# Value rows of two attention layers: narrow fp32 matmuls and ScalarE copies into a zeroed buffer

## The diff under test

Each chunk's value rows are now projected directly: for every chunk and head m one float32 matmul of the chunk's 32 input columns with the head's 32 weight columns writes 32 partitions and 32 columns of one bank. ScalarE copies the bank's four partition groups into the head's columns of `vx`, whose other columns were zeroed once by GpSimd. `rep`, the split into parts, the mask multiplications and the window layer's separate value projection go. Since the zeros must stay, the quantizer's scratch moves out of both buffers. ScalarE waits once for each zeroed buffer, ahead of its first steps.

```diff
-        qn, qg = (quarter(2)[:, k * 2 * I4:(k + 1) * 2 * I4] for k in range(2))
+        qn, qg = (quarter(0)[:, k * 2 * I4:(k + 1) * 2 * I4] for k in range(2))
+        hn, hg = (hh_nat[:, 1, :, :].rearrange("p k n -> p (k n)")[:, k * 2 * I4:(k + 1) * 2 * I4] for k in range(2))
...
+        def own_head(vx, m):
+            return vx[m * C:(m + 1) * C, :, :].rearrange("p c (r m e) -> p (c r) m e", r=R, m=M)[:, :, m, :]
+        def of_head(ps, m):
+            return ps[m * C:(m + 1) * C, :].rearrange("p (c e) -> p c e", e=HD)
...
             pool.wait_ge(zeroed, 2)
+            pool.wait_ge(wq_step, 10)
+            nc.gpsimd.memset(vx_a[:, :, :], 0.0).then_inc(vx_zero, 1)
             first_half(STEPS, 0, late=False)
+            pool.wait_ge(w_turned, HH_TURNED)
+            nc.gpsimd.memset(vx_w[:, :, :], 0.0).then_inc(vx_zero, 1)
             first_half(STEPS, 0, late=True)
...
-            act.activation(rep[:, :, :], const("rep").rearrange("p (u n) -> p u n", n=P), ACT.Copy)
...
-                    act.activation(v_a[0][:, 2 * n:2 * n + 2, :], v_of(bank[KV_BANK[n]]), ACT.Copy).then_inc(a["vhia"], 1)
...
+            def a_values(j):
+                act.wait_ge(p["vxa"], j + 1)
+                for m in range(M):
+                    act.activation(own_head(vx_a, m), of_head(bank[VA_BANK], m), ACT.Copy).then_inc(a["vxa"], 1)
...
-            def b_proj(i):
-                act.wait_ge(p["vw"], i + 1)
-                act.activation(v_w[0], bank[7][:, :].rearrange("p (t n) -> p t n", t=NT), ACT.Copy).then_inc(a["vw"], 1)
+            def b_values(i):
+                act.wait_ge(p["vxw"], i + 1)
+                for m in range(M):
+                    act.activation(own_head(vx_w, m), of_head(bank[VW_BANK], m), ACT.Copy).then_inc(a["vxw"], 1)
...
+            act.wait_ge(vx_zero, 1)
             first_half(STEPS, 0, late=False)
             turn_copies(EARLY_TURNS, len(turns))
+            act.wait_ge(vx_zero, 2)
             first_half(STEPS, 0, late=True)
...
-                    dve.tensor_tensor(of_tiles(vx_a, u), by_tile(bank[u]),
-                                      const("headsel").unsqueeze(1).to_broadcast([P, NT, P]), ALU.mult).then_inc(v["vxa"], 1)
...
-            def values(bank_, u, val):
-                for part in range(2):
-                    last = pe.matmul(bank_[:, :], rep[:, u, :], val[part].rearrange("p t n -> p (t n)"),
-                                     start=(part == 0), stop=(part == 1))
+            def values(bank_, xT, wv):
+                for c in range(NC):
+                    for m in range(M):
+                        last = pe.matmul(bank_[m * C:(m + 1) * C, c * C:(c + 1) * C].rearrange("p (r e) -> p r e", e=HD), xT[:, c * C:(c + 1) * C],
+                                         wv.rearrange("p (r m e) -> p r m e", r=R, m=M)[:, :, m, :], start=True, stop=True)
...
-                for t in range(NT):
-                    last = pe.matmul(bank[7][:, t * P:(t + 1) * P], xT_w[:, t * P:(t + 1) * P], a1_T[:, 2, :],
-                                     start=True, stop=True)
-                last.then_inc(p["vw"], 1)
...
             def b_max(i, t):
                 if t == 0:
                     pe.wait_ge(a["qxw"], R * i + R)
                     pe.wait_ge(v["kxw"], i + 1)
-                    pe.wait_ge(v["vxw"], NT * i + NT)
+                    pe.wait_ge(a["vxw"], M * i + M)
```

More of the change, by code:

```diff
@@ L42 @@
 for _name, _n in [("ident", P), ("cos", NT * HD), ("sin", NT * HD), ("causal", C), ("headsel", P),
-                  ("tril", P), ("rep", CT * P), ("row_head", M), ("row_group", R),
+                  ("tril", P), ("row_head", M), ("row_group", R),
                   ("max_rows", P), ("win", 2 * C)]:
@@ L65, in constant_table @@
     t["tril"] = (p[:, None] // HD == p[None, :] // HD) & (p[None, :] % HD <= p[:, None] % HD)
-    rep = (p[:, None, None] == np.arange(CT)[None, :, None] * C + j[None, None, :])
-    t["rep"] = rep.reshape(P, -1)
     t["row_head"] = he_m[:, None] == np.arange(M)
@@ L99, in build @@
         max_bf = sb("max_bf", [P, P], BF16)
-        rep = sb("rep", [P, CT, P], F32R)
         a0_T = sb("a0_T", [P, 4, P])
@@ L188, in build @@
         hid_f = [sb(f"hid_f{k}", [P, 2, NK, L], F32R) for k in range(2)]
-        v_a, v_w = ([hid_f[0][:, 0, 2 * k + part, :].rearrange("p (t n) -> p t n", t=NT) for part in range(2)] for k in range(2))
+        hn, hg = (hh_nat[:, 1, :, :].rearrange("p k n -> p (k n)")[:, k * 2 * I4:(k + 1) * 2 * I4] for k in range(2))
         hid2_f = quarter(0).rearrange("p (k n) -> p k n", k=NK)
@@ L211, in build @@
             "xqT", "gu", "hqT", "z2",
-            "xTw", "qk", "vw", "vxw", "qkT", "max", "maxT", "scw", "yw", "zw",
+            "xTw", "qk", "vxw", "qkT", "max", "maxT", "scw", "yw", "zw",
             "xTf", "gf", "h1", "h2", "zf")}
@@ L216, in build @@
             "xTa", "qxa", "kxa", "kva", "ya", "xqT", "silu", "hqT",
-            "xTw", "vw", "qxw", "maxT", "exp", "vhia", "xTf", "silu_f", "gelu1", "gelu2", "hi")}
+            "xTw", "vxa", "vxw", "qxw", "maxT", "exp", "xTf", "silu_f", "gelu1", "gelu2", "hi")}
         v = {n: sem("v_" + n) for n in (
-            "sta", "vxa", "sca", "qx", "hid4", "qh", "rope", "vxw", "kxw", "max", "split", "rden", "yw", "xlo", "h0", "lo", "vloa", "vlow", "z3")}
+            "sta", "sca", "qx", "hid4", "qh", "rope", "kxw", "max", "split", "rden", "yw", "xlo", "h0", "lo", "z3")}
         g_centred = sem("g_centred")
         g_lo = sem("g_lo")
+        vx_zero = sem("vx_zero")
         l_step = [sem(f"l_step{k}") for k in range(4)]
@@ L243, in build @@
         EARLY_TURNS = 2
+        HH_TURNED = 5 + 2 * NK
         F4_TURN = len(turns) - 3
@@ L256, in build @@
         KV_BANK = (3, 0)
-        def v_of(ps):
-            return ps[:, :].rearrange("p (t n) -> p t n", t=2)[:, :, P:2 * P]
+        def own_head(vx, m):
+            return vx[m * C:(m + 1) * C, :, :].rearrange("p c (r m e) -> p (c r) m e", r=R, m=M)[:, :, m, :]
+        def of_head(ps, m):
+            return ps[m * C:(m + 1) * C, :].rearrange("p (c e) -> p c e", e=HD)
         GATE_BANK, UP_BANK, TURNH_BANK = (3, 1), (0, 2), (3, 0, 1, 2)
         HIDDEN_BANK = ((1, 2, 5, 6), (4, 7, 5, 6))
-        VALUES_BANK, MAX_BANK, TURNM_BANK, PROB_BANK, SUM_BANK, FFN_BANK = (4, 7, 5, 6), (5, 6, 4, 7), (4, 7, 5, 6), (4, 7), (5, 6), (5, 6, 4, 7)
+        VW_BANK, VA_BANK, TURNQK_BANK, MAX_BANK, TURNM_BANK, PROB_BANK, SUM_BANK, FFN_BANK = 4, 0, (7, 5), (5, 6, 4, 7), (4, 7, 5, 6), (4, 7), (5, 6), (5, 6, 4, 7)
         ORDER = [
@@ L464, in b_turnqk @@
                 for r in range(R):
-                    act.activation(qx_w[:, :, r, :], by_chunk(bank[VALUES_BANK[0]]), ACT.Copy,
+                    act.activation(qx_w[:, :, r, :], by_chunk(bank[TURNQK_BANK[0]]), ACT.Copy,
                                    scale=const("row_group")[:, r:r + 1]).then_inc(a["qxw"], 1)
@@ L511, in c_hidden @@
                     high(i, NK + o, 1, o)
-            STEPS = {"a_turn": a_turn, "a_proj": a_proj, "a_y": a_y, "a_turnq": a_turnq, "a_gate": a_gate, "a_turnh": a_turnh,
-                     "b_turn": b_turn, "b_proj": b_proj, "b_turnqk": b_turnqk, "b_turnm": b_turnm, "b_prob": b_prob,
+            STEPS = {"a_turn": a_turn, "a_proj": a_proj, "a_values": a_values, "a_y": a_y, "a_turnq": a_turnq, "a_gate": a_gate, "a_turnh": a_turnh,
+                     "b_turn": b_turn, "b_values": b_values, "b_turnqk": b_turnqk, "b_turnm": b_turnm, "b_prob": b_prob,
                      "c_turn": c_turn, "c_gate": c_gate, "c_hidden": c_hidden}
+            act.wait_ge(vx_zero, 1)
             first_half(STEPS, 0, late=False)
             turn_copies(EARLY_TURNS, len(turns))
+            act.wait_ge(vx_zero, 2)
             first_half(STEPS, 0, late=True)
@@ L607, in norm_rows @@
                 last.then_inc(l_step[k], 1)
-            def of_tiles(vx, u):
-                return vx[:, u::CT, :]
             def by_tile(ps):
                 return ps[:, :].rearrange("p (t n) -> p t n", t=NT)
[L616 to L620, removed]
             def a_state(j):
@@ L633, in a_state @@
                                        ALU.mult, ALU.add).then_inc(v["sta"], 1)
-            def a_values(j):
-                for u in range(CT):
-                    dve.wait_ge(p["vxa"], CT * j + u + 1)
-                    dve.tensor_tensor(of_tiles(vx_a, u), by_tile(bank[u]),
-                                      const("headsel").unsqueeze(1).to_broadcast([P, NT, P]), ALU.mult).then_inc(v["vxa"], 1)
             def a_scores(j):
@@ L667, in a_quanth @@
                          hid4[:, 2 * half:2 * half + 2, :].rearrange("p t (n k) -> p (t n) k", k=QB),
-                         2 * I4 // QB, qn, qg, qt, q_amax, q_sc, q_inv, split=2)
+                         2 * I4 // QB, hn, hg, qt, q_amax, q_sc, q_inv, split=2)
             def a_norm2(j):
@@ L678, in b_proj @@
                 for n in range(2):
-                    if n == 1:
-                        dve.wait_ge(a["vw"], i + 1)
```

(25 more changed lines are left out.)

## The program it belongs to

```python
Q, K, V = (X @ W.T).reshape(B, L, 16, 8)            # layer 0: linear attention, no softmax
KVc = cumsum(einsum('blhd,blhe->blhde', K, V), axis=1)
Y = einsum('blhd,blhde->blhe', Q, KVc)
Y = einsum('hed,blhd->blhe', Lm @ Lm.T, Y) ; x = layernorm(x + Y @ Wc.T)
x = layernorm(x + fp4_linear(silu(fp4_linear(x, w_gate)) * fp4_linear(x, w_up), w_down))
q, k, v = split(x @ w_attn.T)                       # layer 1: window of 64, rotary q and k
x = layernorm(x + softmax(q k^T / sqrt(8), causal and within 64) v @ w_proj.T)
h = silu(w1 x) * (w2 x); h = gelu(h1 h); h = gelu(h2 h); x = layernorm(x + w3 h)
```

## The kernel as it stood

| What | us |
|---|---|
| median of three runs | 969.93 |
| span of the profiled execution | 967.8 |
| TensorE (PE) busy | 844.9 |
| VectorE (DVE) busy | 595.6 |
| ScalarE (ACT) busy | 347.7 |
| GpSimd (POOL) busy | 109.9 |
| VectorE's four masks of the window layer in one element, line 702 | 2.47 |

### Profiler output for the unedited kernel

The page is one execution under the profiler, slowest core; times in us unless marked ns, Lnnn a source line. Parts: engine busy times, 40 slices in busy tenths (PEclk is TensorE's granted clock), DMA queues, the critical chain, the costliest instruction groups (busy, mean ns, idle before and its releaser), DMA issues.

```text
span 967.8 us, 21516 instructions
## 1 busy us (share of the span) xinstructions
PE 844.9 (87%) x8979; PEld 606.5 (63%) x8979; DVE 595.6 (62%) x1241; ACT 347.7 (36%) x601; POOL 109.9 (11%) x137
## 2 busy tenths in 40 slices
PE   5562999999998999999999899999999899977886
PEld 3542765776567655776567655777567665764565
DVE  4466764857475864857476864957476764954231
ACT  4021423541353423531353423541353423512241
POOL 1000000210011100210012100210012100210011
PEclk9877999999999999999999999999999999998978
DMA  6000000000000000000000000000000000000000
GB/s 205 13 1 0 2 14 1 1 12 3 13 1 1 13 14 1 1 12 3 13 1 1 13 14 1 1 12 3 13 1 1 13 2 2 1 11 1 2 0 12
DMA packets 13466, 10.32 MB, mean 11 GB/s; under 512 B 752, under 2 KB 12096, under 8 KB 13376
## 3 DMA queue, kind: packets, MB, share of 16 engines
q1 hardware_dynamic: 13376, 8.90, 3.0%
HBM read 6.80 MB, written 2.10 MB: 9 GB/s over the span
## 4 chain that ended last, share of the span: by engine, by line
PE 65%; DVE 21%; ACT 7%; issue 5%; POOL 1%; DMA 0%; SPq 0%; POOLq 0%; DVEq 0%; ACTq 0%
PE bank L1017 10%; PE bank L969 9%; PE bank L1003 6%; PE bank L870 3%; PE bank L1077 3%; PE bank L978 3%; PE bank L922 2%; DVE hid_q L554 2%; DVE shared L551 2%; DVE shared L552 2%; PE bank L906 2%; PE bank L1070 2%; PE bank L817 2%; PE bank L1019 2%; PE bank L1067 2%
## 5 line engine op out<-in xcount | busy, mean ns | idle before, releaser
L1017 PE MATMUL bank<-shared_w 128*128 128x384 f32 (+2 forms) x256 | 109.4, 509 | 0.0
L478 ACT ACTIVATE hh_nat<-bank 128x384 f32<-128x384 f32 (+2 forms) x128 | 60.2, 471 | 125.8 <-PE bank L978 125.8
L1066 PE MATMUL bank<-hid_f,hh_T 128*128 128x512 f32 x256 | 101.6, 397 | 0.0
L1070 PE MATMUL bank<-hid_f,hh_T 128*128 128x512 f32 x256 | 100.7, 394 | 0.4 <-POOL hid_f L376 0.4
L1067 PE MATMUL bank<-hid_f,hh_T 128*128 128x512 f32 x256 | 99.8, 390 | 0.0
L969 PE MATMUL bank<-shared_w 128*128 128x384 f32 (+2 forms) x256 | 96.2, 483 | 2.8 <-DVE shared_w L707 2.8
L369 POOL TENSOR_TENSOR ln_ve<-ln_mv,eps 128x4 f32<-128x4 f32 (+1 forms) x40 | 8.0, 199 | 716.2 <-DVE ln_mv L596 716.2
L507 ACT ACTIVATE shared<-bank,s_cols 128x512 f32<-128x512 f32 x64 | 44.1, 689 | 108.9 <-PE bank L1070 108.0
L715 DVE TENSOR_REDUCE max_w<-bank 128x4 f32<-128x384 f32 (+2 forms) x128 | 64.1, 528 | 16.9 <-PE bank L978 15.9
L978 PE MATMUL bank<-win_bf,ident_bf 128*128 128x256 bf16 (+1 forms) x256 | 68.6, 268 | 0.0
L728 DVE RECIPROCAL rope_c<-bank 128x256 f32<-128x256 f32 x16 | 28.1, 1758 | 59.1 <-PE bank L1003 59.1
(11 more groups left out here) (180 smaller groups left out, 1711.4 us busy)
## 6 DMA issues: line engine op xcount, KB each, us to landing
x_in<-in_L_attn_X_dram SPq DMA_DIRECT2D x8, 256.0 KB, 2.8
hh_nat<-in_L_ffn_h_w_dram SPq DMA_DIRECT2D x2, 1024.0 KB
out_dram<-x_out SPq DMA_DIRECT2D x8, 256.0 KB, 2.2
cst<-in_consts_dram SPq DMA_DIRECT2D x1, 596.0 KB, 3.4
shared_w<-in_L_ffn_w_w_dram SPq DMA_DIRECT2D x2, 256.0 KB
x<-in_L_ffn_w_w_dram SPq DMA_DIRECT2D x1, 256.0 KB
yT_w<-in_L_attn_w_attn_dram SPq DMA_DIRECT2D x1, 192.0 KB, 2.6
shared_w<-in_L_ffn_w_down_dram SPq DMA_DIRECT2D x1, 176.0 KB, 2.5
```

Source lines behind the costliest of these rows:

```text
L478: act.activation(prob[c % 4][:, 0:n, :, :], by_block(bank[PROB_BANK[c % 2]])[:, 0:n, :, :], ACT.Exp, scale=float(1.0 / np.sqrt(np.float32( ...
L1017: pe.matmul(ps[:, 0:n, :, :], kx_w[:, c, :, :].rearrange("p m n -> p (m n)"), qx_w[:, c:c + n, :, :], start=True, stop=False, skip_group_c ...
L1066: pe.matmul(ps, w[:, 0, k, :], x[:, 0, k, :], start=(k == 0), stop=False)
L1070: last = pe.matmul(ps, w[:, 0, k, :], x[:, 1, k, :], start=False, stop=(k == NK - 1))
```

## Forecast, written ahead of the run

TensorE was taken to set the loop's pace, about 109 us per element. The terms summed as 969.9 + 10.4 - 0.5 - 0.7 - 1.9 = 977.2 us; predicted 977 us, range 972 to 986, slower by over 0.5% at 0.70.

## On the chip

Change in run time: +1.4%.

The kernel takes 981.21 us in the median of four runs (979.94 to 983.58), the kernel before 968.87 us beside it; the ratio is 1.0144, with a 95% interval of 1.0119 to 1.0169 (the two medians alone divide to 1.0127, inside that interval).

The account below looks back on a forecast made before the run.

Parts of the forecast that it names:

- The late start: Ahead of the loop, ScalarE copies the first transposed input from about 21.5 us instead of 11.07, delaying the chain: plus 10.4 us.
- The rest ahead of the loop: Ahead of the loop, a smaller constant table gives perhaps 0.5 us back.
- what TensorE gives up turns into waits for ScalarE: Window layer: 1.05 us of TensorE goes, but maximum matmuls wait for eight ScalarE copies, 2.45 us per four.
- The narrow matmuls: State layer's replication, about 1.9 us, becomes 128 records taking 1.6: 0.1 us net times 7 elements, about 0.7 saved.
- The last element, where VectorE's masks were on the path: Last element, with no second stream: VectorE's masks were on the path there, so minus 1.9 us.
- The slower alternative: In the loop, a TensorE instruction stall of 1.5 us per element from 232 more records, about 988 us; no chance of its own.
- its alternatives: In the loop: shorter 32-partition copies start maximum matmuls 0.95 us earlier, about 969 us; or instruction stalls, about 988 us.

## Review

### Why the prediction was right, and which terms were off

The main cause of the slower time is one wait ahead of the loop. ScalarE was made to wait for the zeroed buffer before its very first copy, although it writes that buffer only in its later value step. The zeroing itself waits for VectorE's weight quantizer, so the first copy starts at 21.92 us in place of 11.07. With that one wait moved to ScalarE's first write of the buffer, the changed kernel took 970.31 us, 1.0015 of the kernel before; with the wait alone added to the kernel before, that took 978.63 us, 1.0096. The whole change took 981.21 us, 1.0144. The prediction was 977 us with a range of 972 to 986 and slower as the likely side; direction, cause and range held, but the middle lay 4 us too low, and the step that missed is the second below.

- **The late start, forecast at 10.4 us: right.** The first copy moved by 10.85 us. The chain behind it (scores, running sum, norm, quantizer, weight turning) had little slack: with the wait alone the first copy came 10.53 us later, the loop began 9.22 us later and the kernel took 9.3 us more; moving the wait gave 10.9 us back (981.21 to 970.31). The wait for the second zeroed buffer, ahead of the loop too, never held ScalarE up in the trace.
- **The rest ahead of the loop, forecast at minus 0.5 us for the smaller constant table: wrong, and the largest error.** The first transposes of the input start at 9.95 us in both kernels, so the smaller table gave nothing. With the wait out of the way the loop's first copy still came 3.73 us later, and the stretch grew by 15.02 us in all, where 9.9 were forecast. The step that failed: everything else ahead of the loop was taken as unchanged. In the kernel with the wait moved the 3.73 us divide into four parts.
  - 0.13 us stand ahead of the input copy.
  - 1.45 us lie between the input copy and the start of the running sum (11.20 to 31.88 us, before 11.07 to 30.30). The two records of the query projection take 1.76 us in place of 1.10, and the scores matmuls 6.21 us at a mean granted clock of 0.59 (1.00 is full speed), where they took 5.44 at 0.69.
  - 1.06 us lie between there and ScalarE's copy of the attention's result (31.88 to 41.62, before 30.30 to 38.98). Neither kernel has a second stream here, and the four copies take 2.43 us where VectorE's four masks took 2.46. What was added is a stall of 1.39 us named "issue" in the middle of the new value matmuls; in the whole change it is 1.72 us, and this part is longer by 1.68 us (42.27 to 52.63).
  - 1.09 us lie between there and the loop. VectorE's steps on the chain take the same time; TensorE's take longer, above all the 24 records of the down projection. On the chain of waits they show as (before, then with the wait moved; start, us):

```profile
88.62 3.67 PE bank L922 x24
```

```profile
90.83 4.93 PE bank L910 x24
```

  Their granted clock was 0.74 before and 0.54 then. The same records took 4.02 us in the whole change and 4.77 with the wait alone, which has no narrow value matmuls; so the loss is not tied to those. What holds the clock lower in these stages was not tried.
- **In the loop, what TensorE gives up turns into waits for ScalarE: right.** The separate projection's 1.05 us went and the scores began 0.9 us earlier, but the maximum matmuls began at 14.75 us after the element's first copy against 14.68, behind four value copies and four query copies of 2.4 us each. Seven elements took 762.38 us against 762.98: minus 0.6 us, forecast minus 0.7. That the two agree so closely is in part luck: a fall of TensorE's granted clock to 0.50 at the start of an element, which makes the maximum matmuls 1.1 us late before, and 1.1 and 1.7 us late after, came in three of these elements before and in two after. With the query copies put first, the maximum matmuls began at 13.79 us where the clock did not fall; on top of the moved wait that brought the time from 970.31 to 968.26 us, with the clock down at the start of six of the seven elements.
- **The narrow matmuls, forecast at 1.6 us per 128 records: they took 1.30 us.** They write four groups of 32 partitions in turn and overlap, about 10 ns from one record to the next where one record lasts 196 ns. The Trainium skill's page TensorEngine Tiling (Array Packing), under When to Use Tiling, gives fourfold column tiling for a stationary operand of 32 columns; the spacing of 10 ns fits it, and no run here took the tiling away. The smaller price moved little, as the scores matmuls behind wait for ScalarE in any case (1.62 us).
- **The last element, where VectorE's masks were on the path: forecast minus 1.9 us, measured minus 2.42.**
- **The slower alternative, a stall of 1.5 us per element from 232 more records, about 988 us: too high, but not empty.** Along the chain of waits the stalls named "issue" of 1 us or more number 11 before (17.7 us in sum) and 15 after (23.8 us), so four more in the whole run rather than seven. One of the four stands ahead of the loop, in the value step; the other three are in it. Two of the seven elements took 109.95 and 110.65 us after the change, with the maximum matmuls 1.1 and 1.7 us late, but these delays are the lower granted clock and no stalls: the eight query and key records take 3.12 and 3.51 us there in place of 1.99.
- **What neither the forecast nor its alternatives had: falls of the granted clock in the loop.** With the wait moved and the query copies first, the profiled execution has one at the start of six of seven elements; in five of them the eight records take 3.4 to 3.5 us and the maximum matmuls come 1.7 us late. The twelve timed runs of that kernel go from 960.4 us at a mean granted clock of 0.959 to 971.08 us at 0.945. TensorE stood in a stall of 1.70 us just ahead of such an element, but in one of 1.74 us ahead of one without a fall too; what brings the fall is not shown.

TensorE's clock in the linear attention's output step ahead of the loop, the same 248 records before (first fence) and after (second); the columns are the stretch, its length, busy time and records of each engine, and the granted clock:

```profile
34.00:39.00 5.00, 3.29 (x248) 3.07 (x248) 0.00 (x0) 0.01 (x1) 0.00 (x0) 1.00 0.03 7
```

```profile
47.60:52.60 5.00, 3.91 (x248) 3.64 (x248) 0.00 (x0) 0.00 (x0) 0.00 (x0) 0.50 0.03 7
```

At 1.00 the array runs at 2.4 GHz, at 0.50 at 1.2 GHz; in the 6.50 us ahead of the step (41.1 to 47.6) TensorE was busy for 1.79 us, between the stall and ScalarE's copies. Here the lower clock cost 0.62 us of busy time and nothing in the length of the stretch, which has a stall in both kernels. The Trainium skill's page TensorE: Matmul & The Clock Gate, in its part on the clock gate, describes the same two levels and that an idle array is throttled. These rows agree; that the clock fell in some elements of the loop and not in others, behind stalls of the same length, they do not explain.

### What to carry to other kernels

A one-time wait in front of a loop is paid almost in full when the first element's work is a serial chain: put the wait at the first use of what it guards, not at the head of the engine's program. When work moves from the busiest engine to an idle one, look at what the idle engine does next in its order; here eight copies in an unlucky order took back the 0.9 us per element that TensorE had gained. Price the stages ahead of the loop by rows of their own: TensorE's stalls and its granted clock are others there than in the loop. And read the mean granted clock of each run before a difference of a few tenths of a per cent is put down to an edit.

### What the runs showed of the hardware

A copy by ScalarE of 512 columns takes 587 ns for 32 partitions and about 600 ns for 128: the size that counts is the columns of one partition, so four copies of a quarter of the partitions cost as much as four full ones. From ScalarE's line records of the kernel after (duration ns min/median/max):

```profile
L471 ACT ACTIVATE hh_nat<-bank x32: 569/587/590, 123.9 to 881.1; 32x512 f32<-32x512 f32 x32
```

TensorE's stalls of 1.1 to 2.0 us named "issue" go with the transfers of the instruction queue. That queue moved 84 packets and 1.38 MB before, 100 packets and 1.64 MB after, and also 84 with the wait alone and 100 in the other three kernels. The chain of waits has 11 such stalls before and 13 with the wait alone, and 14, 15, 15 and 15 in the four kernels with narrow value matmuls. Each of these 83 stalls ends 1.2 to 1.7 us after a packet of this queue has ended, and that packet started 0.5 to 1.6 us ahead of the stall. Why most packets bring no such stall is not shown.

The Trainium skill's page on the runtime, Runtime: NRT & Kernel Launch, under Instruction fetch mechanics, says that instruction memory is refilled in blocks of 16 KiB and that crossing a block is mostly hidden. The packets agree in size (1.64 MB over 100 is 16.4 KB); what comes with 15 of them is not hidden here, 23.8 us on the chain of waits, and by the measurement it has to be counted.
